# First attention as one list of 16 steps, mask on VectorE, rotary halves exchanged by transfers

**Profiler page.** One profiled execution on the slowest core, in us unless ns is written; L12 is line 12 of the kernel. 1 busy time (PEld: TensorE's weight loads), 2 busy tenths in 40 slices (PEclk: granted clock), 3 DMA queues, 4 the chain that ended last, 5 costly groups with the idle time before them and its releaser, 6 DMA issues. The chain is left out here.

```text
span 1908.2 us, 25777 instructions
## 1 busy us (share of the span) xinstructions
PE 1639.1 (86%) x8600; PEld 1241.2 (65%) x8600; DVE 1232.5 (65%) x2288; ACT 774.2 (41%) x1684; POOL 498.2 (26%) x405
## 2 busy tenths in 40 slices
PE   6799998999889997999649999999497787788958
PEld 1577786777677786777446888876376444544647
DVE  5488876788588876888564455454725665766444
ACT  2354544454344543445222222221324654655241
POOL 0553423343153423332112222220450000000250
PEclk9899999999989999999858999999799998999879
DMA  5210101000010101000102222120200000000011
GB/s 193 61 45 12 50 1 37 25 29 23 3 50 12 45 7 34 18 1 1 46 5 74 88 60 88 49 66 1 57 10 1 1 1 1 1 1 1 23 61 45
DMA packets 34714, 63.28 MB, mean 33 GB/s; under 512 B 4621, under 2 KB 4621, under 8 KB 34595
## 3 DMA queue, kind: packets, MB, share of 16 engines
q1 hardware_dynamic: 33875, 61.70, 10.4%
q10 hardware_dynamic: 720, 0.06, 0.0%
HBM read 59.64 MB, written 2.11 MB: 32 GB/s over the span
## 5 line engine op out<-in xcount | busy, mean ns | idle before, releaser
L766 ACT ACTIVATE a_probs<-banks,a_negmax 128x128 f32<-128x128 f32 (+3 forms) x256 | 134.9, 528 | 229.0 <-DVE a_negmax L811 228.8
L607 POOL TENSOR_TENSOR a_turned<-a_by_cos,a_by_sin 128x512 f32<-128x512 f32 x80 | 104.0, 1300 | 377.4 <-DVE a_by_sin L798 377.2
L1517 ACT ACTIVATE a_stack_probs<-banks,a_negmax 128x128 f32<-128x128 f32 (+3 forms) x256 | 120.8, 524 | 114.1 <-DVE a_negmax L1569 113.0
L821 DVE TENSOR_SCALAR a_probs<-a_probs,a_rsum 128x128 f32<-128x128 f32 (+3 forms) x256 | 156.3, 611 | 9.0
L811 DVE TENSOR_REDUCE a_negmax<-banks 128x1 f32<-128x128 f32 (+3 forms) x256 | 122.0, 481 | 62.0 <-PE banks L698 59.4
L1436 PE MATMUL banks<-ident,a_stack_probs 128*128 128x128 f32 x640 | 104.4, 290 | 49.8 <-ACT a_stack_probs L1517 24.3
L1569 DVE TENSOR_REDUCE a_negmax<-banks 128x2 f32<-128x256 f32 (+3 forms) x128 | 105.0, 820 | 59.7 <-PE banks L1425 58.5
L826 DVE TENSOR_TENSOR a_pt_lo<-banks,a_pt_hi 128x512 fp32r<-128x512 f32 x160 | 109.4, 686 | 45.0 <-ACT a_pt_hi L776 43.5
L1025 POOL TENSOR_TENSOR e_w_lo<-e_raw,e_w_hi 128x512 fp32r<-128x512 f32 x54 | 72.2, 1358 | 251.8 <-ACT e_w_hi L1019 251.7
L798 DVE TENSOR_TENSOR a_by_sin<-a_plain,a_table 64x512 f32<-64x512 f32 x160 | 125.8, 786 | 2.2
L94 PE MATMUL banks<-a_wo_hi,a_o_hi 128*128 128x512 f32 x256 | 106.6, 416 | 23.8 <-issue 11.9
(11 more groups left out here) (263 smaller groups left out, 4381.5 us busy)
## 6 DMA issues: line engine op xcount, KB each, us to landing
a_raw<-in_chunks SPq DMA_DIRECT2D x72, 256.0 KB, 2.6
e_raw<-in_expert_chunks SPq DMA_DIRECT2D x54, 256.0 KB, 2.8
m_wmod<-in_wmod SPq DMA_DIRECT2D x6, 1024.0 KB, 12.5
m_wmod<-in_wmod SPq DMA_DIRECT2D x24, 256.0 KB, 3.6
p_raw<-in_l_chunks SPq DMA_DIRECT2D x12, 256.0 KB, 3.0
x_first<-in_x SPq DMA_DIRECT2D x8, 256.0 KB, 7.0
a_raw<-in_wv_chunks SPq DMA_DIRECT2D x8, 256.0 KB, 2.5
x<-in_x SPq DMA_DIRECT2D x8, 256.0 KB, 4.0
```

The costliest lines, as they stand in the source:

```text
L766: eng.activation(probs[:, unit % 2, h, 0:w], score_banks[n % 3][:, 0:w], ACT.Exp, bias=negmax[:, n % ring:n % ring + 1], accum_out=rowsum[ ...
L821: eng.tensor_scalar(p_, p_, rsum[:, n % ring:n % ring + 1], None, ALU.mult)\
L1517: act.activation(probs[:, s % 2 * 2 + i, row[u]:row[u] + (u + 1) * P], score_banks[:, n % 2 * 2 + i, 0:(u + 1) * P], ACT.Exp, bias=negmax[ ...
```

**Timings so far.**

- time, median of 3 runs: 1908.33 us
- the profiled execution: own time, span: 1909.98 us, 1908.2 us
- PE, DVE, ACT, POOL busy over the span: 1639.1, 1232.5, 774.2, 498.2 us
- mean granted TensorE clock: 0.939 of full speed
- first attention, about 79 to 937 us: 858 us

**Task.**

```python
H, KV, HD = 32, 8, 128
q = (x @ wq).reshape(B, T, H, HD).transpose(0, 2, 1, 3)      # k, v with KV heads
q = q * cos + rotate_half(q) * sin                           # rotate_half: [-x2, x1]
k = k * cos + rotate_half(k) * sin
scores = einsum('bhtd,bhsd->bhts', q, repeat(k, 4)) / sqrt(HD)
scores = where(tril(ones((T, T))), scores, -inf)
out = einsum('bhts,bhsd->bhtd', softmax(scores), repeat(v, 4))
return out.transpose(0, 2, 1, 3).reshape(B, T, H * HD) @ wo
```

**Modification.** Five things. The list covers all 16 steps, written out without a loop. The mask matmul goes, and scores are only as wide as the unit needs; one VectorE instruction adds a mask, negates, takes the maximum and writes the masked scores to SBUF, where ScalarE takes the exponential in place; a bank is free again after that instruction. For the rotary product two transfers exchange the halves of `plain`, and VectorE makes two products in place of three. The second attention's scores get narrower in the first unit too. `y` is no longer zeroed first. The scaling of the probabilities stays on VectorE.

```diff
-    sin = np.concatenate([sin[:HD0 // 2], -sin[HD0 // 2:]], axis=0)
+    sin = np.concatenate([-sin[HD0 // 2:], sin[:HD0 // 2]], axis=0)
...
-STEPS = 2 * B
+STEPS = KV0 * B
...
-                    eng.wait_ge(s_["exped"], tr.before("S") + max(n - 2, 0))
...
-                    width = max(2 * P, (u + 1) * P)
-                    q = [t[:, s % 2, h, u * P:(u + 1) * P] for t in qk]
-                    kk = [t[:, s % 2, REP, 0:width] for t in qk]
-                    bank = score_banks[n % 3]
-                    three_passes(eng, bank[:, 0:width], q, kk, 0, True, False)
-                    eng.matmul(bank[:, u * P:(u + 1) * P], g.eye16[:, :], g.mask[:, :], start=False, stop=True)\
-                       .then_inc(s_["scores"], 1)
+                if n >= 3:
+                    pe.wait_ge(s_["maxed"], n - 2)
...
+                three_passes(pe, score_banks[n % 3][:, 0:(u + 1) * P], [t[:, s % 2, h, u * P:(u + 1) * P] for t in qk],
+                             [t[:, s % 2, K_HEAD, 0:(u + 1) * P] for t in qk], 0, True, True)\
+                    .then_inc(s_["scores"], 1)
...
-                    eng.activation(probs[:, unit % 2, h, 0:w], score_banks[n % 3][:, 0:w], ACT.Exp,
-                                   bias=negmax[:, n % ring:n % ring + 1],
+                act.activation(p_, p_, ACT.Exp, scale=-1.0, bias=negmax[:, n % ring:n % ring + 1],
+                               accum_out=rowsum[:, n % ring:n % ring + 1]).then_inc(s_["exped"], 1)
...
-                    "PROJ": [("copy", 0), ("turned", 4)], "V": [("hi", 0)]}
+                    "PROJ": [("copy", 0), ("high", 6)], "V": [("value", 0)]}
...
-                    eng.tensor_reduce(negmax[:, n % ring:n % ring + 1], score_banks[n % 3][:, 0:(u + 1) * P],
-                                      AX_X, ALU.max, negate=True).then_inc(s_["maxed"], 1)
+                if h == 0 and unit >= 2:
+                    s2, u2 = divmod(unit - 2, TT)
+                    dve.wait_ge(s_["turned_mm"], done("T", s2, u2, u2))
+                dve.tensor_tensor_reduce(out=probs[:, unit % 2, h, 0:w], in0=score_banks[n % 3][:, 0:w],
+                                         in1=g.shade[:, TT * P - w:], scale=-1.0, scalar=-NEG, op0=ALU.add,
+                                         op1=ALU.min, accum_out=negmax[:, n % ring:n % ring + 1])\
+                   .then_inc(s_["maxed"], 1)
...
-                    eng.tensor_tensor(by_cos[:, :], plain[:, slot, :], table[:, 0, :], ALU.mult)
-                    for a, z in ((0, half), (half, 0)):
-                        last = eng.tensor_tensor(by_sin[z:z + half, :], plain[a:a + half, slot, :],
-                                                 table[a:a + half, 1, :], ALU.mult)
-                    last.then_inc(s_["rotated"], 1)
+            def swap(op):
+                n, half = number(op), HD0 // 2
+                sync.wait_ge(*evacuated(op))
+                if n >= 2:
+                    sync.wait_ge(s_["roped"], n - 1)
+                for a, z in ((0, half), (half, 0)):
+                    sync.dma_start(swapped[z:z + half, n % 2, :], plain[a:a + half, n % 2, :])\
+                        .then_inc(swapped_in[n % 2], 16)
+            def rotate(op):
+                n = number(op)
+                dve.wait_ge(swapped_in[n % 2], (n // 2 + 1) * 32)
+                dve.tensor_tensor(swapped[:, n % 2, :], swapped[:, n % 2, :], table[:, 1, :], ALU.mult)
+                dve.tensor_tensor(plain[:, n % 2, :], plain[:, n % 2, :], table[:, 0, :], ALU.mult)\
+                   .then_inc(s_["rotated"], 1)
...
-                    "PROJ": [("rotate", 3)],
-                    "V": [("lo", 3)], "OUT": [("add", 4)]}
+                    "PROJ": [("rotate", 4)], "V": [("value", 3)], "OUT": [("add", 4)]}
...
-            dve.memset(g.y[:, :, :], 0.0).then_inc(s_["zeroed"], 1)
-            dve.wait_ge(s_["zeroed"], 1)
+                if s < B:
+                    dve.tensor_copy(y, bank[:, :]).then_inc(freed[bank_of(op)], 1)
...
-            for part, lag in (("rope", 2), ("lo", 5))]
+            for part, op in with_weights(late(ops, {"PROJ": [("rotate", 4), ("lo", 7)]})):
...
-                w = max(2, u + 1) * P
+                w = (u + 1) * P
...
+        g.shade = sb("shade", [P, TT * P], BF16)
```

More of the change, by code:

```diff
@@ L356, with attention_order @@
 V_AT = ((1, 0), (1, 4), (2, 4), (3, 2))
-STEPS = 2 * B
-KINDS = ("S", "T", "PV", "O", "OUT", "PROJ", "V")
-def attention_order(more):
+STEPS = KV0 * B
+K_HEAD = REP
+def attention_order():
+    first = [("PROJ", 0, K_HEAD), ("PROJ", 0, 0), ("V", 0, 0, 0), ("PROJ", 0, 1), ("V", 0, 0, 1), ("PROJ", 0, 2),
+             ("V", 0, 0, 2), ("PROJ", 0, 3), ("V", 0, 0, 3)]
     ops = []
@@ L381, in attention_order @@
         extra = {}
-        if s + 1 < STEPS or more:
-            for x, at in zip((4, 0, 1, 2, 3), PROJ_AT):
+        if s + 1 < STEPS:
+            for x, at in zip((K_HEAD, 0, 1, 2, 3), PROJ_AT):
                 extra.setdefault(at, []).append(("PROJ", s + 1, x))
-        if s == 0 or (s == STEPS - 1 and more):
+        if s % 4 == 0:
             for t, at in enumerate(V_AT):
-                extra.setdefault(at, []).append(("V", 1 if s == 0 else 0, t))
+                extra.setdefault(at, []).append(("V", s // 4, 1, t))
+        if s % 4 == 3 and s + 1 < STEPS:
+            for t, at in enumerate(V_AT):
+                extra.setdefault(at, []).append(("V", s // 4 + 1, 0, t))
         for u in range(TT):
@@ L404, in attention_order, with weight_order @@
     ops.append(("OUT", s, TT - 1))
-    return ops
+    return first, ops
+def weight_order(first, ops):
+    at = {op: n for n, op in enumerate(first + ops)}
+    begin = len(first)
+    out = [(0, w) for w in (("K", 0, 0), ("Q", 0, 0), ("Vw", 0, 0), ("Vw", 1, 0), ("Q", 1, 0), ("Q", 2, 0),
+                            ("Q", 3, 0))]
+    for kv in range(KV0):
+        if kv:
+            for x in (K_HEAD, 0, 1, 2, 3):
+                out.append((at["PROJ", 2 * kv - 1, x] + 6, ("K", 0, kv) if x == K_HEAD else ("Q", x, kv)))
+        for h in range(REP):
+            out.append((at["OUT", 2 * kv - 1, TT - 1] + 1 + h if kv else begin + 8 + 3 * h, ("O", h, kv)))
+    for pair in range(1, PAIRS):
+        out += [(at["V", pair - 1, 1, TT - 1] + 8 + n, ("Vw", n, pair)) for n in range(2)]
+    return sorted(out, key=lambda x: x[0])
 def late(ops, lags):
@@ L413, in late @@
             due[at + lag].append((part, op))
-    return [x for place in due for x in place]
+    return [(at, part, op) for at, place in enumerate(due) for part, op in place]
 def layer0_attention(nc, g, chunks, wv_chunks, rope):
@@ L430, in layer0_attention @@
         plain = sb("plain", [P, 2, T])
-        by_cos = sb("by_cos", [P, T])
-        by_sin = sb("by_sin", [P, T])
+        swapped = sb("swapped", [P, 2, T])
         turned = sb("turned", [P, 2, T])
@@ L450, in layer0_attention @@
         freed = [sem(f"freed{r}") for r in range(2)]
-        full = attention_order(True)
-        PER = {k: sum(op[0] == k for op in full) for k in KINDS}
-        PER["O"] = STEPS * TT
+        first, rest = attention_order()
+        ops = first + rest
+        weights = weight_order(first, rest)
         MM = ("PROJ", "V", "OUT")
-        first_ops = [("PROJ", 0, 4), ("PROJ", 0, 0), ("V", 0, 0), ("PROJ", 0, 1), ("V", 0, 1), ("PROJ", 0, 2),
-                     ("V", 0, 2), ("PROJ", 0, 3), ("V", 0, 3)]
@@ L458, in layer0_attention @@
[L458 to L564, removed]
@@ L566, in chunk_views, with number, done @@
-        def chunk_views(tr, what, which, kv):
-            c = tr.n["W", (what, which), kv]
+        n_of, seen = {}, {}
+        for op in ops:
+            for kind in (op[0], "MM") if op[0] in MM else (op[0],):
+                n_of[kind, op] = seen.get(kind, 0)
+                seen[kind] = n_of[kind, op] + 1
+        chunk_of = {w: c for c, (_, w) in enumerate(weights)}
+        def number(op):
+            return n_of[op[0], op]
+        def done(*op):
+            return n_of[op[0], op] + 1
@@ new lines, in unit_of, with bank_of, evacuated, emptied @@
+        def unit_of(s, u):
+            return s * TT + u
+        def bank_of(op):
+            return n_of["MM", op] % 2
+        def evacuated(op):
+            m = n_of["MM", op]
+            return freed[m % 2], m // 2 + 1
+        def emptied(pe, op):
+            m = n_of["MM", op]
+            if m >= 2:
+                pe.wait_ge(freed[m % 2], m // 2)
+        def chunk_in(c):
+            return raw_in[c % RAW], (c // RAW + 1) * 16
+        def chunk_views(what, which, of):
+            c = chunk_of[what, which, of]
@@ L575, in chunk_views @@
             return c, hi, lo, src
[L577 to L592, removed]
@@ L842, in turns, with with_weights @@
-        def turns(eng, body):
-            body(eng, Turn(-1, ahead=True))
-            body(eng, Turn(0))
-            with eng.Fori(1, PAIRS - 1) as it:
-                body(eng, Turn(it))
-            body(eng, Turn(PAIRS - 1, more=False))
```

(163 more changed lines are left out.)

270 lines of the change are left out of this document (59 added, 211 removed).

**Forecast.** TensorE was taken to bound the first attention, VectorE the nearest rival. 1908 us less 31 (mask product), plus 25 (waiting for VectorE), less 10 (saved work) gave 1892, say 1893 us; range 1862 to 1922 us.

**Outcome.** Slower: a run takes 8.4% more time than it did.

The changed kernel took 2068.94 us (median of 4 runs, 2061.41 to 2074.93) against 1908.38 us before on the same chip: 1.0839 times as long, 95% interval 1.0801 to 1.0877. The prediction was 1893 us, and its range ended at 1922 us.

What follows compares the result with a forecast made beforehand.

Steps and rivals of the forecast that it cites:

- The mask product, 31 us off TensorE: First attention: dropping the mask matmul saves TensorE 0.12 us each, over 256 about 31 us, nearly all on the path.
- The 128-column products: First unit's scores in both attentions, 256 to 128 columns: some 15 us saved at best, counted as nothing.
- the rival that named them as the way to slower: 128-column products cost 0.1 us more on each of 256, 26 us; with waits, about 1932 us; slower overall given 0.28.
- The masked maximum at the cost of the old one: VectorE, between scores and exponential: the maximum that now includes the mask was taken to cost the same as before.
- The length of the wait: VectorE before its rotary step: 1 to 1.5 us for the swapped halves, 80 times; transfers 2 us or a little more.
- Most of the 100 us falls into VectorE's idle time; I give TensorE 25 us more.: First attention: VectorE's waits for the transfers mostly fall into its idle time; TensorE waits 25 us more for VectorE.
- The one list entry more: VectorE's rotary step comes only one list entry later, so it still waits 1 to 1.5 us for the transfer.
- The saved product gives back 10 us: VectorE loses one of three rotary multiplications, about 63 us busy; this takes 10 us off TensorE's added waiting.

**Why the prediction was wrong.**

The main cause: VectorE works its list in order and stood 121 us (from 79 us on; 145 us over the whole trace) before the rotary step until the transfers of the swapped halves had landed, and the low parts of the probabilities, which TensorE needs next, stood behind it. With the same transfers issued but no longer waited for by VectorE the kernel took 1928.9 us (one run); with the wait it took 2068.9 us. That wait costs 140 us. The second cause is the place of the rotary step in VectorE's list, one entry later than before, 89 us. The kernels that show these two prices multiply the projection without exchanging its halves, so they measure time and are no replacement. With some 10 us for the traffic, not clear of noise, they turn a kernel of 1830 us, 78 us faster than before, into one 161 us slower.

Point by point:

- **The mask product, 31 us off TensorE.** Right in its mechanism. With the old rotary product and its old lags put back, all else as changed, the kernel took 1858.9 us against 1911.6 us before, 53 us less and so more than the 31 us. That holds the mask, the narrower scores, the list without a loop and the dropped zeroing together; they were not taken apart. In the trace the product behind the scores no longer starts late.
- **The 128-column products.** Counting nothing was right, and the rival that named them as the way to slower was wrong. In the changed kernel's timeline they start 0.11 us apart where 256 columns go at 0.12 us: nothing is saved, nothing is lost.
- **The masked maximum at the cost of the old one.** Nearly right: 122.6 us busy for 122.0 us, and 20.7 us more for reading the accumulator, 81 ns each. The kernel that keeps it is faster than before all the same.
- **The length of the wait.** Guessed at 1 to 1.5 us each and about 100 us in all; 121 us over the 77 steps from 79 us on is 1.6 us; 105 of the 121 us fall after the pair's first issue; in the other 16 us its transfers had not been issued yet. The transfers' own time was guessed at 2 us or a little more; it is 2.3 us from issue to landing, but the two of a pair are issued one after the other, 1.11 us for both, and the second lands 2.8 us after the first issue in the median of 76 pairs, 4.8 us at most. A term somewhat mis-sized, not the failure.
- **"Most of the 100 us falls into VectorE's idle time; I give TensorE 25 us more."** This step failed. It said that VectorE's waiting would largely be absorbed. VectorE did have 200 us idle, but that was an average over the stage, and the wait doesn't fall into the old gaps: it comes at fixed places in the list, often with finished high parts behind it. TensorE's wait for the low parts of the probabilities went from 35.7 to 126.8 us, that before the output projection, behind low parts of VectorE too, from 23.8 to 48.8 us, and 121 us of VectorE's wait cost 140 us of the kernel. The 25 us were 140.
- **The one list entry more, taken for a harmless shift.** The prediction saw the entry only as less waiting for the transfer. Without any transfer, moving VectorE's two products from three entries behind the projection to four took the kernel from 1830.3 to 1918.8 us (one run), 89 us. At three, they fill time in which VectorE would wait for a high part, and a low part follows them. At four they lie between two low parts, and the scaling behind them runs beside GpSimd's sum of the two products and takes 1.48 us instead of 0.42 us. The scalings and products together are busy 43 us longer for the same work; that this and the order make up the 89 us is argued from the traces, and their shares stay open. Delaying GpSimd and ScalarE by two entries cost nothing (1830.3 against 1830.0 us).
- **The saved product gives back 10 us.** The place of the lag hid it: at the same short lag, two products took 1830.0 us and three 1858.9 us, 29 us less. It was under-sized, not wrong in kind.
- **The clock was left out.** After such gaps TensorE's matmuls go at the lower of its two levels (1.2 and 2.4 GHz), 0.42 us apart instead of 0.23 us, for some microseconds. Its mean granted clock in the first attention fell from 0.98 to about 0.91. The clock goes with TensorE's wait for the low parts: 0.99 with 13.7 us of it, 0.98 with 23.8 us, 0.94 with 65.7 us in the kernels without the wait for transfers, 0.90 with 126.8 us in the changed one (clock from 79 to 850 us). A shortfall of 0.02 over 858 us before is 17 us, one of 0.09 over 1019 us after some 92 us; so about 75 us of the loss goes with the clock. This is an estimate from the granted clock, and part of the 140 and 89 us above, not beside them.

The sum by the runs: 1830 us with two products, no transfer and the short lag; plus 89 us for VectorE's entry, plus 10 us for the traffic, plus 140 us for waiting for it, is 2069 us. These are differences of successive kernels, so they must add up; the two middle ones ran once, and the 10 us are within the spread of repeated runs. Against the prediction, 176 us too low: 115 us are the wait, 89 us the entry, 10 us the traffic, and the mask and the saved product gave back 22 and 19 us more than it said; some 3 us are left. The last check is the other way round: with the transfers kept and the rotary steps four entries later, VectorE waited 3.0 us from 79 us on, and the kernel took 1903.8 us, 165 us less than the changed one. That these four entries do not come down to 1830 us was not explained by a run.

**What to carry to other kernels.**

A wait in an in-order engine is priced by what stands behind it in the list, not by how idle the engine is on average: look in the timeline for the work that is ready and blocked, and who waits for it. Where compute is replaced by a transfer, count from the producer's end to the consumer's start, issue of every piece included, and put the consumer as many entries back as cover that time. And shift one engine's place by one entry alone before believing that a lag is free: here one entry cost 89 us on VectorE, and two cost nothing on GpSimd and ScalarE. Look too at what comes directly behind the instruction that sets another engine free.

**What the runs showed of the hardware.**

Two float32r products of 128 columns start as far apart as two of 256, 0.11 and 0.12 us. From the timeline of the changed kernel:

```profile
157.50 0.28 PE L95 MATMUL banks<-a_qk_lo,a_qk_hi 128*128 128x128 f32 x1
157.61 0.27 PE L96 MATMUL banks<-a_qk_hi,a_qk_lo 128*128 128x128 f32 x1
157.72 0.44 PE L94 MATMUL banks<-a_pt_hi,a_v_hi 128*128 128x512 f32 x1
...
385.77 0.28 PE L95 MATMUL banks<-a_wv_lo,h_hi_attention 128*128 128x256 f32 x1
385.89 0.28 PE L96 MATMUL banks<-a_wv_hi,h_lo_attention 128*128 128x256 f32 x1
```

A bfloat16 mask product of 128 columns between float32r ones costs 0.12 us of TensorE's time in the kernel before (0.04 us to the next start, and 0.31 us instead of 0.23 us to the one behind it), as much as a 256-column float32r product. A transfer from SBUF to SBUF of 128 KB lands 2.3 us after its issue, nearly as late as 256 KB from HBM, 2.7 us in the same kernel. The Trainium skill, "DMA: Bandwidth & Descriptors", section "Anatomy of one DMA — SWDGE (gpsimd) path", gives a fixed cost of about 2 us for each transfer on another path, the one through GpSimd, most of it the receipt of the write; 2.3 and 2.7 us for 128 and 256 KB agree with a cost that is mostly fixed.
